# Graph layer kernel: later projection slots, a cubic root step, table preloads and a last scaling on VectorE

## The edit

TensorE projects a finished block at unit 3 of the next pair (odd blocks) or unit 19 (even ones) instead of 1 and 17, and the steps that read the projection move one or two units on. The inverse square root, three Newton steps behind a bit guess, becomes one third-order step and one Newton step. ScalarE gets three small activations in the first part that name a function ahead of its use. In the last pair the steps of the chain before the last (log, tanh, m_norm, coefs) stand one unit earlier. The last block's rows are scaled by VectorE instead of ScalarE.

```diff
--- before.py
+++ after.py
@@ -61,19 +61,19 @@
 
 
 AHEAD = 2 * PERIOD
-FIRST_EVEN, EVEN_PE, EVEN_ACT = 30, 17, 16
+FIRST_EVEN, EVEN_PE, EVEN_ACT = 30, 19, 16
 STORED = 2
-PAIR_PE = dict(project=1)
-PAIR_ACT = dict(lift=0, v_tanh=4, squares=9, log=14, tanh=19,
+PAIR_PE = dict(project=3)
+PAIR_ACT = dict(lift=0, v_tanh=6, squares=9, log=14, tanh=19,
                 store_0=AHEAD + 5, store_1=AHEAD + 6, store_2=AHEAD + 7, store_3=AHEAD + 8)
-PAIR_DVE = dict(sums=6, y=11, log_argument=16, m_norm=21, coefs=26, residual=AHEAD + 1, variance=AHEAD + 2,
+PAIR_DVE = dict(sums=7, y=11, log_argument=16, m_norm=21, coefs=26, residual=AHEAD + 1, variance=AHEAD + 2,
                 shift=AHEAD + 3)
 PAIR_POOL = dict(rest=26)
-SHORT_ACT = dict(lift=0, v_tanh=4, squares=7, log=10, tanh=13, store_0=21, store_1=22, store_2=23, store_3=24)
-SHORT_DVE = dict(sums=6, y=9, log_argument=12, m_norm=15, coefs=18, residual=21, variance=22, shift=23)
+SHORT_ACT = dict(lift=0, v_tanh=5, squares=7, log=10, tanh=13, store_0=21, store_1=22, store_2=23, store_3=24)
+SHORT_DVE = dict(sums=7, y=9, log_argument=12, m_norm=15, coefs=18, residual=21, variance=22, shift=23)
 SHORT_POOL = dict(rest=19)
-LAST_ACT = dict(v_tanh=20, squares=23, log=26, tanh=28)
-LAST_DVE = dict(sums=22, y=25, log_argument=28, m_norm=30, coefs=31, residual=31, variance=31, shift=31)
+LAST_ACT = dict(v_tanh=20, squares=23, log=25, tanh=27)
+LAST_DVE = dict(sums=22, y=25, log_argument=28, m_norm=29, coefs=30, residual=31, variance=31, shift=31)
 
 LOAD_X, STORE, LAST_X, SHORT_STORE = 8, 14, 26, 30
 
@@ -88,6 +88,7 @@
          self.rest, self.part) = self.views(near, n, (2, 2, 2) + 9 * (1,))
         (self.rsq, self.arg, self.rec, self.lg, self.alpha, self.beta_2, self.double, self.dot, self.c_y, self.c_b,
          self.y_sq) = self.views(far, n, (2,) + 10 * (1,))
+        self.arg_rec = far[:, 2 * n:4 * n]
         self.n = n
 
     @staticmethod
@@ -163,6 +164,7 @@
         b_layer = sb("b_layer", [P, D])
         ident = sb("ident", [P, P])
         ones = sb("ones", [P, 1])
+        unused = sb("unused", [P, 8])
         b_sq = sb("b_sq", [P, 2])
         x_sq = sb("x_sq", [P, ALL_TILES])
         x_dot = sb("x_dot", [P, ALL_TILES])
@@ -379,17 +381,17 @@
 
 
                 half, t, clamped = N.half[:, 0:n], N.norm[:, 0:n], N.clamped[:, 0:n]
-                guess = N.rsq[:, 0:n]
-                v.tensor_scalar(half, clamped, -0.5, None, ALU.mult)
+                guess, z = N.rsq[:, 0:n], N.arg_rec[:, 0:n]
                 step(v.tensor_scalar(guess.bitcast(I32), clamped.bitcast(I32), -0.5, ROOT_GUESS, ALU.mult, ALU.add))
-                for i in range(3):
-                    step(v.tensor_tensor(t, half, guess, ALU.mult))
-                    step(v.tensor_tensor(t, t, guess, ALU.mult))
-                    made = guess if i < 2 or rsq is None else rsq
-                    last = v.scalar_tensor_tensor(out=made, in0=t, scalar=1.5, in1=guess, op0=ALU.add, op1=ALU.mult)
-                    if i < 2:
-                        step(last)
-                return last
+                v.tensor_scalar(half, clamped, -27.0 / 1024.0, None, ALU.mult)
+                step(v.tensor_tensor(t, clamped, guess, ALU.mult))
+                step(v.tensor_tensor(z, t, guess, ALU.mult))
+                step(v.scalar_tensor_tensor(out=t, in0=z, scalar=-10.0 / 3.0, in1=z, op0=ALU.add, op1=ALU.mult))
+                step(v.scalar_tensor_tensor(out=guess, in0=t, scalar=5.0, in1=guess, op0=ALU.add, op1=ALU.mult))
+                step(v.tensor_tensor(t, half, guess, ALU.mult))
+                step(v.tensor_tensor(t, t, guess, ALU.mult))
+                return v.scalar_tensor_tensor(out=guess if rsq is None else rsq, in0=t, scalar=0.5625, in1=guess,
+                                              op0=ALU.add, op1=ALU.mult)
 
             def norm(N, step, n):
                 step(root(N, step, n))
@@ -572,6 +574,12 @@
                     step(root(N, step, n, N.scale))
                     v.scalar_tensor_tensor(out=N.shift, in0=N.mean_sum, scalar=-0.5, in1=N.scale,
                                            op0=ALU.mult, op1=ALU.mult).then_inc(s["shift_made"], 1)
+                    if c == PAIRS:
+                        dve.wait_ge(s["shift_made"], c + 1)
+                        for i, t in enumerate(tiles):
+                            last = v.tensor_scalar(y[:, t, :], y[:, t, :], N.scale[:, i:i + 1], N.shift[:, i:i + 1],
+                                                   ALU.mult, ALU.add)
+                        last.then_inc(out_made, 1)
 
                 return (("sums", sums), ("y", y_of_v), ("log_argument", norms_and_log),
                         ("m_norm", lambda: ask_tanh(N, step, s, c)),
@@ -684,6 +692,13 @@
                 act.wait_ge(s["tanh_asked"], count + 1)
                 a.activation(N.th, N.m_norm, ACT.Tanh).then_inc(s["tanh_taken"], 1)
 
+            prepared = itertools.count()
+
+            def prepare(function):
+
+                n = next(prepared)
+                a.activation(unused[:, n:n + 1], ones[:, :], function)
+
             def number_stages(p):
                 N, s = L_numbers[p], L_s
                 return (lambda: take_log(N, s, "log_asked", "log_taken", p), lambda: take_tanh(N, s, p),
@@ -737,7 +752,7 @@
                 return lift + (("v_tanh", v_tanh), ("squares", squares),
                                ("log", lambda: take_log(N, s, "log_asked", "log_taken", c)),
                                ("tanh", lambda: take_tanh(N, s, c))) + \
-                    tuple((f"store_{i}", lambda i=i: scale(i)) for i in range(n // STORED))
+                    tuple((f"store_{i}", lambda i=i: scale(i)) for i in range(n // STORED) if c < PAIRS)
 
             def tail():
                 lift_block(BLOCKS - 1)
@@ -749,13 +764,15 @@
             act.dma_start(w_embed[:, 0:D], embed).then_inc(embed_in, DMA)
             act.dma_start(b_embed[:, :], embed_bias.rearrange("(a n) -> a n", a=1).to_broadcast([P, D]))\
                 .then_inc(embed_in, DMA)
+            act.wait_ge(consts_set, 2)
             take_first_log, take_first_tanh, take_h_log = number_stages(0)
             for g in range(PERIOD + 1):
                 if g < PERIOD:
                     lift_x(g)
                 if g > 0:
                     take_u(g - 1)
-                run(((12, take_first_log), (13, take_first_tanh)), g)
+                run(((11, lambda: prepare(ACT.Ln)), (12, take_first_log), (12, lambda: prepare(ACT.Tanh)),
+                     (13, take_first_tanh), (13, lambda: prepare(ACT.Ln))), g)
             load_adj(act, 0, FILLED_BY_SP, QUADS_OF_ACT)
             for g in range(4):
                 take_px(g)
```

## The program it belongs to

```python
def _norm(v): return jnp.maximum(jnp.linalg.norm(v, axis=-1, keepdims=True), EPS)
def log_map_zero(y):
    n = _norm(y)
    return jnp.arctanh(jnp.clip(n, 0.0, MAX_TANH)) * y / n
def exp_map_zero(v):
    n = _norm(v)
    return jnp.tanh(n) * v / n
def h_mul(x, W): return exp_map_zero(log_map_zero(x) @ W)

h = h_mul(x, embed)
h = h_add(h, embed_bias[None, :])
neigh = exp_map_zero(adj @ log_map_zero(h))
out = h_mul(jnp.concatenate((x, neigh), axis=1), layer)
out = h_add(out, layer_bias[None, :])
return _layernorm(x + out, axis=-1)
```

## Baseline

| what | value |
| --- | --- |
| time, median of 3 runs | 937.28 us (937.17 to 943.62) |
| the profiled execution | 945.2 us, span 943.0 us |
| PE busy | 887.1 us (94%) |
| DVE busy | 781.2 us (83%) |
| ACT busy | 396.7 us (42%) |
| POOL busy | 730.6 us (77%) |
| mean granted clock of TensorE | 0.976 |
| chain of waits by engine | PE 78%, DVE 8%, ACT 5%, ACTq 4% |

### One profiled run, no edit

How to read it: one execution, slowest core, us unless ns; L and a number is a source line. 1 busy time by engine, 2 the same in 40 slices (tenths; PEclk the granted TensorE clock), 3 DMA queues, 4 the chain that set the end, 5 groups by cost and what they waited for, 6 DMA issues and landing times.

```text
span 943.0 us, 10206 instructions
## 1 busy us (share of the span) xinstructions
PE 887.1 (94%) x3096; PEld 548.1 (58%) x3096; DVE 781.2 (83%) x1408; ACT 396.7 (42%) x694; POOL 730.6 (77%) x646
## 2 busy tenths in 40 slices
PE   7789999999999999999999999988999999998970
PEld 7645456666666656666666566645665655665640
DVE  4997976698889889888898889866888887988976
ACT  7841534344335443444335433334334443354432
POOL 7560699887988889888987888777887878889740
PEclk9999999999999999999999999998999999998995
DMA  9999999999999999999999999999999999999500
GB/s 204 231 316 305 315 304 307 322 331 337 326 323 325 353 332 330 318 350 338 325 336 318 346 328 324 299 307 294 314 322 321 342 324 313 330 325 322 161 23 22
DMA packets 283909, 282.02 MB, mean 299 GB/s; under 512 B 9936, under 2 KB 281936, under 8 KB 283856
## 3 DMA queue, kind: packets, MB, share of 16 engines
q1 hardware_dynamic: 147056, 140.99, 52.9%
q10 hardware_dynamic: 133920, 132.53, 47.7%
q0 software_dynamic: 2880, 7.87, 2.8%
HBM read 277.15 MB, written 4.19 MB: 298 GB/s over the span
## 4 chain that ended last, share of the span: by engine, by line
PE 78%; DVE 8%; ACT 5%; ACTq 4%; issue 3%; POOL 1%; DMA 0%; SPq 0%; DVEq 0%
PE psum L909 44%; PE psum L922 10%; PE psum L921 10%; PE psum L923 10%; ACTq L278 4%; DVE a_in L370 2%; PE psum L969 2%; ACT L L697 1%; POOL a_low L829 1%; PE psum L970 1%; ACT L L665 1%; ACT a_high L634 1%; ACT u_squared L669 1%; ACT y L657 1%; PE psum L957 0%
## 5 line engine op out<-in xcount | busy, mean ns | idle before, releaser
L829 POOL TENSOR_TENSOR a_low<-a_in,a_high 128x512 fp32r<-128x512 f32 x472 | 588.9, 1281 | 121.3 <-ACT a_high L634 121.0
L370 DVE STREAM_TRANSPOSE a_in<-a_in 128x2048 f32<-128x2048 f32 x256 | 575.0, 2288 | 90.2 <-DMA a_in<-adj 88.9
L909 PE MATMUL psum<-a_in,L 128*128 128x512 f32 x1104 | 520.1, 599 | 0.0
L634 ACT ACTIVATE a_high<-a_in 128x1024 fp32r<-128x1024 f32 x236 | 246.8, 1056 | 462.0 <-issue 194.8
L909 PEld LDWEIGHTS psum<-a_in,L 128*128 128x128 f32 x1104 | 209.3, 191 | 169.2 <-issue 149.6
L921 PE MATMUL psum<-a_high,L_high 128*128 128x512 f32 x472 | 280.2, 594 | 2.9 <-POOL a_low L829 2.8
L922 PE MATMUL psum<-a_low,L_high 128*128 128x512 f32 x472 | 187.9, 398 | 0.0
L923 PE MATMUL psum<-a_high,L_low 128*128 128x512 f32 x472 | 185.9, 394 | 0.0
L921 PEld LDWEIGHTS psum<-a_high,L_high 128*128 128x128 f32 x472 | 89.7, 190 | 74.0 <-issue 62.8
L922 PEld LDWEIGHTS psum<-a_low,L_high 128*128 128x128 f32 x472 | 89.4, 189 | 66.6 <-issue 55.6
L923 PEld LDWEIGHTS psum<-a_high,L_low 128*128 128x128 f32 x472 | 88.6, 188 | 21.0
(11 more groups left out here) (196 smaller groups left out, 523.8 us busy)
## 6 DMA issues: line engine op xcount, KB each, us to landing
a_in<-adj SPq DMA_DIRECT2D x260, 512.0 KB, 10.7
a_in<-adj ACTq DMA_DIRECT2D x252, 512.0 KB, 12.9
x_rows<-x POOLq DMA_DIRECT2D x32, 128.0 KB, 6.6
x_all<-x SPq DMA_DIRECT2D x28, 128.0 KB, 4.3
out<-y POOLq DMA_DIRECT2D x28, 128.0 KB, 5.7
x_all<-x SPq DMA_DIRECT2D x6, 64.0 KB, 2.4
out<-y SPq DMA_DIRECT2D x6, 64.0 KB, 1.8
x_all<-x ACTq DMA_DIRECT2D x2, 64.0 KB, 2.3
```

Of the source, the lines that this page charges most:

```text
L370: v.transpose(unit, unit).then_inc(unit_turned, 1)
L634: a.activation(a_high[:, h % HIGH_SLOTS, :, :].rearrange("p i (g r) -> p g i r", r=R), a_in[slot][:, :, columns_of(at)].rearrange("p g (i ...
L829: last = g_e.tensor_tensor(a_low[slot][:, :, columns], a_in[slot][:, :, columns], rounded.bitcast(F32), ALU.subtract)
L909: last = t_e.matmul(bank, L[:, UNIT_TILES * w + i, :], a_in[slot][:, :, at + R * i:at + R * (i + 1)], start=begins and i == (SPLIT_TILES i ...
```

## Timing with the edit

Run time went up by 0.75%.

| | before | after |
| --- | --- | --- |
| time, median of 20 runs each | 936.88 us | 947.08 us |
| the profiled execution | 945.2 us, span 943.0 us | 954.6 us, span 952.5 us |
| PE busy | 887.1 us | 889.0 us |
| DVE busy, instructions | 781.2 us, 1408 | 784.6 us, 1350 |
| chain of waits: PE, POOL | 78%, 1% | 72%, 6% |

The ratio of after to before is 1.0075, with a 95% interval of 1.0047 to 1.0103: slower, by less than 2%. Ratios here leave out the runs of a kernel that lie more than 1.5% above its fastest, so for a kernel whose times spread widely the median of all runs is given too.

The account below looks back on a forecast made before the run. TensorE was taken to set the pace in the main part, small VectorE operations behind the last matmul. Terms: -4.5 - 1.2 - 1.0 + 1.4 - 0.3 = -5.6 us, giving 931.7 us, range 927 to 938.

Parts of the forecast that it names:

- TensorE's waits for the lift cost 10.1 us, up to 8.9 can go, half of that reaches the end: Main part, projection slots: two units later, TensorE's waits for the lift mostly go; -4.5 us at the end.
- The other side: TensorE's pace is in truth set by the arrival of adj: Main part: removed waits return as waits for units; late last transpose costs 2.6+ us; 939 us; over 1% slower 0.04.
- The early coefs make the last matmuls 2.6 us late, and 1.4 us of it reaches the end: Last pair: coefs, waiting for a tanh, stand ahead of the last transpose; VectorE's 1.3 us other work absorbs part; +1.4 us.
- Three roots give 1.2 us, the scaling on VectorE 1.0: Behind the last matmul: each root loses two 0.2 us operations, -1.2 us; scaling falls from 1.65 to 0.6, -1.0 us.
- The preloads hide little: ScalarE's preloads in the first part: little hidden since it is busy; with one root's two operations saved, -0.3 us.

## Review

### Why the prediction was wrong

Predicted were 931.7 us, in a range of 927 to 938; measured were 947.08 us against 936.88, a ratio of 1.0075 (1.0047 to 1.0103).

**The main cause.** The loss comes from the projection's new slots: with TensorE's projection alone put back to units 1 and 17, and all else as changed, the kernel took 938.15 us beside 937.7, a ratio of 1.0006 (0.9975 to 1.0037) where the whole change has 1.0075 (1.0047 to 1.0103). The way is through the loads of adj. They have a congested state: an issue takes 3.4 us instead of 0.4, a load lands after 15.3 us instead of 10.9, and adj comes at 288 GB/s instead of 323, which is 3.6 us a unit where TensorE needs 3.11. The kernel before falls into it too, around 610 us. There ScalarE, held by its issues, lifts the finished even block late, TensorE waits 3.44 us for the lift at unit 17 and then projects, 6.3 us in which no slot comes free, and the next issues are short again (median 0.5 us). In the new slot, unit 19, the lift is done and TensorE waits for none of them; the changed kernel was in the congested state from about 700 us to the end of the loads, but for some 30 us behind a wait for GpSimd at 780 us. With the projection put back the kernel fell into the congested state at the same place and left it behind a 3.7 us wait at 749 us; with only the even blocks' projection put back it left it behind a 3.5 us wait at 747 us, and took 943.06 us (1.0024, 0.9983 to 1.0064). That the slots decide is shown by the times. That the stop is what shortens the issues is read from the profiles: in the kernel before the median issue fell behind each of the four waits for an even block's lift, from 2.2 to 3.3 us down to 0.45 to 0.75 us. It is not isolated, and a wait of 3.9 us without the projection behind it did not do it.

**"TensorE's waits for the lift cost 10.1 us, up to 8.9 can go, half of that reaches the end": the step that failed.** The waits went, to 1.2 us. They were read as a loss and nothing else. The term stood at -4.5 us; the slots cost 6.5 us by the difference of the two ratios above, and 9.8 by that of the medians. In place of the gain came waits for GpSimd's part of the split, 21.1 us instead of 2.8, because ScalarE's splits stand behind its slow issues and the units land late.

**"The other side: TensorE's pace is in truth set by the arrival of adj".** This rival, in which the removed waits come back as waits for a unit, is the one that came, with its sign; it was given 939 us, and slower by over 1% only 0.04. What it left out is that the rate of adj is not one number: it falls by 11% (323 to 288 GB/s) once the queues are behind. The profile of the kernel before could have warned: from 610 to 650 us adj came at 279 GB/s, and TensorE's longest wait for a lift stands at the end of exactly that stretch.

**Not the cause: VectorE's stalls.** The sums moved by one unit and the projection by two, so VectorE waited 46.9 us for projections instead of 13.9. It looks like the culprit and isn't. With the projection put back and the later tanh and sums left, VectorE stalled 37.3 us in the chain and the time was 938.15 us. With the projection at its new slots and the steps behind it moved on too, it stalled only 28.8 us and the time was 960.48 us, a ratio of 1.0252 (1.0178 to 1.0325).

**"The early coefs make the last matmuls 2.6 us late, and 1.4 us of it reaches the end": right in kind, the size not settled.** coefs waited 2.6 us for the tanh and stood ahead of the last transpose, as forecast. Two kernels that differ in these places alone, with the old projection slots, took 939.72 and 935.57 us; the intervals of their ratios (1.0001 to 1.0069 and 0.9962 to 1.0019) overlap a little, so the 4.15 us between the medians are a central value. In their profiles the last matmul ended at 907.9 and 903.3 us, but 1.4 us of that VectorE had lost ahead of these places. That leaves 3.2 us, against 2.6 forecast: the last transpose started 4.7 us later, and GpSimd idled 3.9 us ahead of its last part. VectorE's slack of 1.3 us was there (the span ended 27.7 and 29.0 us behind the last matmul), so some 1.9 us reach the end by the profiles.

**"Three roots give 1.2 us, the scaling on VectorE 1.0": the roots right, the scaling half.** A root took 2.08 us from its first operation to the one behind it (917.29 to 919.37), and takes 1.67 now (928.43 to 930.10): 0.41 us, three times. The scaling was forecast at 0.6 us on VectorE; no run shows that, it takes 1.12 us instead of ScalarE's 1.65, so it gives 0.5 us and not 1.0. The Trainium skill, "VectorE: DVE Perf Modes", section "The perf-mode tier table (the rule you actually need)", says that a float32 tensor_scalar from and to SBUF can run at twice the rate. No gain of that kind is seen here: its 1.12 us for four tiles of 128x128 is beside 1.14 us for four scalar_tensor_tensor of the same size. With the slots and the last pair's places undone, so that only root, preloads and scaling were left, the kernel took 935.57 us beside 938.2, a ratio of 0.9991 (0.9962 to 1.0019): a gain of 0.8 us by the ratio, not clear of zero.

**"The preloads hide little": not contradicted.** They were not run alone. In the tail before, the table load (1.28 us at 923.17) already began 3.6 us ahead of the log that used it (926.80), without a preload.

**What stays open.** The wait alone is not enough: with TensorE waiting at unit 17 but projecting at 19 the kernel took 951.34 us, a ratio of 1.0102 (1.0027 to 1.0177), and a wait of 3.9 us brought ScalarE's issues down to 1.5 us for only some 40 us. The changed kernel's own wait of 3.9 us for GpSimd did as little. Whether it takes one unbroken stop of a certain length (wait and projection together were 6.3 us in the kernel before) was not tried. Nor is it settled what puts the queues into the congested state; refills issued one unit later ended anywhere between 931.28 and 976.09 us. The odd blocks' slot may cost some of the rest (943.06 against 938.15 us), but the intervals of these two ratios overlap.

### What to carry to other kernels

Before removing a short wait of the pacing engine, look at what the transfer queues do on both sides of it: the duration of an issue, the time to landing and the rate, stretch by stretch. If issues go from long to short behind the wait, the wait may be what regulates the loads: try its removal alone before other changes are added to it. And be wary of moving a hook that waits for another engine ahead of the last piece of work on the pacing path, even by one unit: here it made the last matmul some 3 us late.

### What was not expected of the hardware

The same loads, of the same packet sizes, came at 323 GB/s with issues of 0.4 us and at 288 GB/s with issues of 3.4 us; with all chain steps two units later the second state lasted from about 700 us to the end of the loads. An issue then held ScalarE's stream for longer than its split of a unit takes (3.4 against 1.06 us). A wait of TensorE also lengthens what follows it: behind the 3.44 us wait the same pairs of small matmuls grew from 0.49 to 0.78 us, and with the 3.7 us wait of the kernel with the projection put back they took 0.80 us. The granted clock shows why: it was 0.52 from 648 to 652 us of the kernel before, and 0.50 from 748 to 752 us with the projection put back, both the lower level (1.2 of 2.4 GHz), against 1.00 from 200 to 400 us. Behind its 3.9 us wait for GpSimd the changed kernel had 0.50 from 780 to 785 us.
